# The place of two ScalarE Relus in a clip, and one or two PSUM banks for the expert output, in a gated mixture-of-experts block

## The chip, the cores and the metric

The kernel runs on one core of one Trainium2 chip. Its engines are TensorE (PE), VectorE (DVE), ScalarE (ACT), GpSimd (POOL) and SyncE (SP). The metric is the device time of one execution in microseconds. The kernel before takes 289.45 us, the median of three runs (289.12 to 289.92).

## The reference

The block adds two gated branches to `x` (16 sequences of 128 tokens, width 128). The first is cross attention with 16 heads of 8 channels. The second, where the change lies, is a mixture of 16 experts with the best 4 for each token:

```python
xn = xf * rsqrt(mean(xf*xf) + EPS) * norm_scale
gate_full = ...                      # softmax over the 4 largest of 16 logits, 0 for the other experts
h = einsum('th,ehd->etd', xn, w1) + b1[:, None, :]
a = minimum(h[..., ::2], LIMIT)      # LIMIT = 7, ALPHA = 1.702
b = clip(h[..., 1::2], -LIMIT, LIMIT)
s = a * sigmoid(ALPHA * a) * (b + 1.0)
y = einsum('eti,eih->eth', s, w2) + b2[:, None, :]
t = einsum('eth,te->th', y, gate_full)
x = x + tanh(g_ffn) * (normed_x + t)
```

All 16 experts are computed for all tokens, and the gates make the choice. A product in fp32 is made of three fp16 products: high by high, low by high, high by low.

## The kernel before, in words

The attention stage and the gates fill roughly the first 150 us. After them comes the expert stage. The 2048 tokens are cut into four groups of 512 (`n` from 0 to 3), and each group passes the 16 experts (`e`) in order; `k = 16 n + e` counts the passes. Each engine has its own list of instructions, written out in program order, and semaphores tie the lists together. No scheduler moves anything.

One expert pass goes through these steps:

- PE, `up(n, e)`: two products of three matmuls (L1083, L1084, L1085), each 128 by 512. The first makes `ha`, the input of SiLU; the second makes `hb`, the linear half. Their PSUM banks go round in threes, so `up(k)` waits until `gated` and `hid` of pass `k - 3` have been made.
- ACT, L602: SiLU of `ha`, in place.
- The clip of `hb`. For most passes DVE does its lower end in L902 and its upper end inside `hid`. For the experts in `CLIPS_BY_ACT` (1, 4, 6, 9, 12, 14) of groups 1 to 3, ACT does it by two Relus in place: `clip_top` (L577) and `clip_bottom` (L583), the second waiting for the first by the semaphore `clip_step`. These are called clipped passes here; there are 18.
- DVE: `gated` (L912) is SiLU capped and multiplied by the gate; `hid` (L922, or L919 in a clipped pass) multiplies it by the linear half. `hid` lies in SBUF in three slots, so it waits for `hidl` of pass `k - 3`.
- ACT, L571, `hidden_hi`: `hidh`, the fp16 high part. POOL, L424: `hidl`, the fp16 rest.
- PE, `down(n, e)`: three matmuls from `hidh` and `hidl` that add to `p_y`, the sum over the experts. In PE's list it stands three passes behind: after `up(n, e)` comes `down` of pass `k - 3` (`LAG = 3`).

ACT's list in pass `e` is: SiLU of `e`; in a clipped pass `clip_top`; `hidden_hi` of pass `k - 1`; in a clipped pass `clip_bottom`.

A group ends three passes into the next one. PE runs `down` of the last three experts behind `up` 0, 1 and 2 of the next group. ACT then copies `p_y` into `ysb` (`collect`, L588), ahead of SiLU of expert 3. In the kernel before there is one `p_y` bank, so `down(n, 0)`, behind `up(n, 3)`, waits for `ysb_ready`, that is, for that copy. After `down(n, 0)` come two matmuls for the bias `b2` (L1121, L1122). Ahead of `down(n, 2)` PE transposes `ysb` into the bank `p_out` (`tokens_out`, L1130, four transposes), DVE adds the result to the residual (`finish`, L894), and SP stores it. After the last group the same steps stand in `tail`.

Of the kernel before, what the change touches and what calls it, by code (L numbers as in the profile page):

```python
# [16 lines left out]
ACT = mybir.ActivationFunctionType  # L17
# [5 lines left out]
B, S, D = 16, 128, 128  # L23
H, DH = 16, 8
E, I, TOP = 16, 128, 4
GROUP = 4
N = GROUP * S
G = B // GROUP
# [12 lines left out]
HID_SLOTS = 4  # L41
# [9 lines left out]
def flamingo_block(nc, x, ctx_mem, seq_len, g_xattn, g_ffn, key_bias, norm_scale, wg, bg, w1, b1, w2, b2, out):  # L51
# [4 lines left out]
    with ExitStack() as stack:  # L56
        def sb(name, shape, dt=F32):
            return stack.enter_context(nc.sbuf_tensor(name, shape, dt))
# [4 lines left out]
        def sems(names):  # L63
            return [sem(n) for n in names.split()]

        def ring(name, shape, dt=F32, slots=2):
            return [sb(f"{name}{p}", shape, dt) for p in range(slots)]
# [4 lines left out]
        res = sb("res", [S, B * D])  # L72
        outb = sb("outb", [S, B * D])
# [5 lines left out]
        w2h = sb("w2h", [I, E * D], F16)  # L79
        w2l = sb("w2l", [I, E * D], F16)  # L80
        xh = sb("xh", [D, B * S], F16)
        xl = sb("xl", [D, B * S], F16)
        gT = sb("gT", [D, B * S], F16)
        lg = sb("lg", [S, B, E + TOP])

        idf = sb("idf", [S, S])
# [18 lines left out]
        out_scale = sb("out_scale", [S, 1])  # L105
# [10 lines left out]
        b2h = sb("b2h", [2 * E, D], F16)  # L116
        b2l = sb("b2l", [2 * E, D], F16)
# [36 lines left out]
        hidh = ring("hidh", [I, N], F16, HID_SLOTS)  # L154
        hidl = ring("hidl", [I, N], F16, HID_SLOTS)
        ysb = sb("ysb", [D, N])

        bank = [stack.enter_context(nc.psum_tensor(f"bank{n}", [128, 512], F32)) for n in range(8)]
# [13 lines left out]
        p_gate_rows = (bank[5][:, N // 2:N // 2 + S], bank[5][0:GROUP * E, N // 2 + S:N], bank[7][0:GROUP * E, N // 2:N // 2 + S])  # L172
        p_b1 = bank[7][:, 0:2 * E]

        p_g, p_y, p_out = bank[4:6], bank[6], bank[7]
        gates_dram = nc.dram_tensor("gates_dram", (E, B, S), F32, kind="Internal").ap()


# [18 lines left out]
        below_ready, expo_ready, gst_ready, gT_done, gT_ready, b1_T, b1_ready, b2hi_ready, b2_ready = sems(  # L197
            "below_ready expo_ready gst_ready gT_done gT_ready b1_T b1_ready b2hi_ready b2_ready")
# [4 lines left out]
        ysb_ready, oT_done, outb_ready, stored = sems("ysb_ready oT_done outb_ready stored")  # L203

        gate_rows_ready, gates_stored, b1top_ready, clip_step = sems("gate_rows_ready gates_stored b1top_ready clip_step")
# [4 lines left out]
        def p_ha(k):  # L210

            return bank[k % 2] if k < GATES_BY_PE else bank[(0, 1, 4)[(k - GATES_BY_PE) % RING]]

        def p_hb(k):

            return bank[2 + k % 2] if k < GATES_BY_PE else bank[(2, 3, 5)[(k - GATES_BY_PE) % RING]]
# [10 lines left out]
        def clipped_by_act(n, e):  # L227

            return n > 0 and e in CLIPS_BY_ACT

        def at(t, w=D):

            return bass.ds(t * w, w)
# [5 lines left out]
        def early(b, n):  # L239

            return isinstance(b, int) and b < n
# [191 lines left out]
        def _(act):  # L433
# [69 lines left out]
            def gate_rows_out(part):  # L503

                act.wait_ge(gT_done, part + 2)
                if part == 0:
                    nc.scalar.activation(gate_rows[0:GROUP * E, S:2 * S], p_gate_rows[1], ACT.Copy)
                    nc.scalar.activation(gate_rows[:, 0:S], p_gate_rows[0], ACT.Copy).then_inc(gate_rows_ready, 1)
                else:
                    act.wait_ge(gT_ready, 3)  # L510
                    nc.scalar.activation(gate_rows[0:GROUP * E, 2 * S:3 * S], p_gate_rows[2], ACT.Copy).then_inc(gate_rows_ready, 1)
# [54 lines left out]
            def hidden_hi(n, e):  # L566
                k = E * n + e
                act.wait_ge(hid_ready, k + 1)
                if not early(k, HID_SLOTS):
                    act.wait_ge(down_done, k + 1 - HID_SLOTS)  # L570
                nc.scalar.activation(hidh[e % HID_SLOTS][:, :], hid[k % RING][:, :], ACT.Copy).then_inc(hidh_ready, 1)  # L571

            def clip_top(n, e):

                k = E * n + e
                act.wait_ge(hb_done, k + 1)
                nc.scalar.activation(p_hb(k)[:, :], p_hb(k)[:, :], ACT.Relu, bias=b1top[:, e:e + 1],  # L577
                                     scale=-1.0).then_inc(clip_step, 1)

            def clip_bottom(n, e):  # L580

                act.wait_ge(clip_step, len(CLIPS_BY_ACT) * (n - 1) + CLIPS_BY_ACT.index(e) + 1)
                nc.scalar.activation(p_hb(E * n + e)[:, :], p_hb(E * n + e)[:, :], ACT.Relu, bias=span[:, 0:1],  # L583
                                     scale=-1.0).then_inc(lin_ready, 1)

            def collect(n):
                act.wait_ge(down_done, E * (n + 1))
                nc.scalar.activation(ysb[:, :], p_y[:, :], ACT.Copy).then_inc(ysb_ready, 1)  # L588

            def group(n, first):  # L590
                for e in range(E):
                    k = E * n + e
                    if e == LAG and not first:
                        collect(n - 1)
                    act.wait_ge(ha_done, k + 1)
                    if k < GATES_BY_PE:
                        if not early(k, 2):
                            act.wait_ge(gated_ready, k - 1)
                        target = silu[e % 2]
                    else:  # L600
                        target = p_ha(k)
                    nc.scalar.activation(target[:, :], p_ha(k)[:, :], ACT.Silu, bias=b1a[:, e:e + 1],  # L602
                                         scale=ALPHA / W_SCALE).then_inc(silu_ready, 1)
                    if clipped_by_act(n, e):
                        clip_top(n, e)
                    if e >= 1:
                        hidden_hi(n, e - 1)
                    elif not first:
                        hidden_hi(n - 1, E - 1)
                    if clipped_by_act(n, e):  # L610
                        clip_bottom(n, e)
                    if first and e == LAST_GATES + 2:
                        gate_rows_out(1)
                    if first and e + EARLY_EXPERTS < E:
                        expert_hi(e + EARLY_EXPERTS)

            def tail(n):
                hidden_hi(n, E - 1)
                collect(n)

            act.wait_ge(b1_ready, 1)
            act.wait_ge(b1top_ready, 1)
            run_groups(act, group, tail)


        @block.vector
        def _(dve):
# [263 lines left out]

            def finish(n):
                dve.wait_ge(oT_done, n + 1)
                nc.vector.scalar_tensor_tensor(outb[:, at(n, N)], p_out[:, :], out_scale[:, 0:1], res[:, at(n, N)],  # L894
                                               ALU.mult, ALU.add).then_inc(outb_ready, 1)

            def group(n, first):
                for e in range(E):
# [25 lines left out]
                    if e == LAG + 3 and not first:  # L924
                        finish(n - 1)
# [10 lines left out]
        def _(pe):  # L936
# [101 lines left out]
            for j in range(2):  # L1038
                last = nc.tensor.transpose(p_b1[:, j * E:(j + 1) * E], b1r[:, j:2 * I:2], idf[0:E, 0:E])
# [41 lines left out]
            def product(dst, wh, wl, ah, al, start, stop):  # L1081

                nc.tensor.matmul(dst, wh, ah, start=start, stop=False)  # L1083
                nc.tensor.matmul(dst, wl, ah, start=False, stop=False)  # L1084
                return nc.tensor.matmul(dst, wh, al, start=False, stop=stop)  # L1085
# [22 lines left out]
            def down(n, e):  # L1108
                k = E * n + e
                pe.wait_ge(hidl_ready, k + 1)  # L1110
                if early(k, E):
                    pe.wait_ge(w2lo_ready, k + 1)
                if e == 0 and not early(k, 1):
                    pe.wait_ge(ysb_ready, n)
                product(p_y[:, :], w2h[:, e * D:(e + 1) * D], w2l[:, e * D:(e + 1) * D], hidh[e % HID_SLOTS][:, :],
                        hidl[e % HID_SLOTS][:, :], e == 0, e == E - 1).then_inc(down_done, 1)
                if e == 0:

                    if n == G - 1:
                        pe.wait_ge(gT_ready, 3)  # L1120
                    nc.tensor.matmul(p_y[:, :], b2h[:, :], gT[0:2 * E, at(n, N)], start=False, stop=False)  # L1121
                    nc.tensor.matmul(p_y[:, :], b2l[:, :], gT[0:2 * E, at(n, N)], start=False, stop=False)  # L1122

            def tokens_out(n):

                pe.wait_ge(ysb_ready, n + 1)
                if not early(n, 1):
                    pe.wait_ge(outb_ready, n)
                for c in range(GROUP):
                    last = nc.tensor.transpose(p_out[:, c * S:(c + 1) * S], ysb[:, c * S:(c + 1) * S], idf[:, :])  # L1130
                last.then_inc(oT_done, 1)

            def group(n, first):
# [45 lines left out]
```

## Time and profile before

| | |
|---|---|
| runs | 289.12, 289.45, 289.92 us; median 289.45 |
| the profiled execution | 288.78 us |
| its span, first to last instruction | 287.0 us |
| busy share of the span | PE 83%, DVE 81%, ACT 72%, POOL 48% |
| mean granted TensorE clock | 0.86 of 2.4 GHz |

The profiled execution is 1.78 us longer than its span, and 0.67 us shorter than the median of the runs. PE is given as busy while a matmul is in flight, and matmuls overlap: a matmul row of 0.38 us is followed by the next one 0.22 us later. For PE the distance between two starts says more than the duration. DVE and ACT also start an instruction a little before the last one ends, so on these engines too the pitch from start to start is read. A remark in brackets behind a row is the idle time of the engine ahead of it and what ended it.

### The profile page before, as it was taken

To read this page: it belongs to the slowest core of one execution; us is meant where nothing else is said; L and a number is where in the kernel's file an instruction comes from. 1 tells how busy PE (TensorE), PEld (TensorE's weight loads), DVE (VectorE), ACT (ScalarE), POOL (GpSimd) and SP (SyncE) were. 2 spreads that over 40 slices of the span, in tenths; PEclk is the share of its full clock that TensorE was granted. 3 is DMA by queue.
4 is the path that set the end of the run, shared out by engine and by line. 5 is a ranking of instruction groups with operands and counts; after the bars stand their busy time and mean duration, and the time that the engine had idled before them with its cause. 6 is when DMAs were issued, how large, how long until landed. Compare 5 with 4: busy or idle time off the path is not lost.

```text
span 287.0 us, 5755 instructions
## 1 busy us (share of the span) xinstructions
PE 238.6 (83%) x1925; PEld 127.1 (44%) x1925; DVE 233.1 (81%) x632; ACT 205.6 (72%) x417; POOL 137.0 (48%) x188
## 2 busy tenths in 40 slices
PE   0558898978888898864799999899998999899963
PEld 0335565555655565543234333344434444244411
DVE  5866888898898997575999999878888887878861
ACT  3447777887787887544898876886877778777760
POOL 2942333333344443225177776455554565545550
PEclk9999997576657757555899999999999999999985
DMA  3557800000000000000089264433444364535001
GB/s 73 168 151 255 244 1 2 3 1 2 2 0 3 3 2 0 2 1 0 14 128 155 52 129 133 135 121 112 132 136 130 97 166 138 124 122 161 6 0 37
DMA packets 19022, 22.58 MB, mean 79 GB/s; under 512 B 2817, under 2 KB 11313, under 8 KB 18993
## 3 DMA queue, kind: packets, MB, share of 16 engines
q1 hardware_dynamic: 18416, 22.21, 29.4%
q8 instruction: 15, 0.25, 0.4%
q14 instruction: 15, 0.11, 0.1%
q10 hardware_dynamic: 576, 0.01, 0.1%
HBM read 21.03 MB, written 1.18 MB: 77 GB/s over the span
## 4 chain that ended last, share of the span: by engine, by line
DVE 39%; PE 31%; issue 11%; POOL 9%; ACT 7%; DMA 1%; POOLq 0%; DVEq 0%
DVE bank L902 7%; PE bank L993 7%; POOL hidl L424 6%; PE bank L957 5%; DVE gated L912 4%; PE bank L946 4%; DVE hid L922 4%; DVE bank L678 3%; ACT hidh L571 3%; PE bank L967 3%; PE bank L1083 2%; DVE q2T L726 2%; DVE hid L919 2%; PE bank L1002 2%; ACT bank L583 2%
## 5 line engine op out<-in xcount | busy, mean ns | idle before, releaser
L424 POOL TENSOR_TENSOR hidl<-hid,hidh 128x512 f16<-128x512 f32 x64 | 74.1, 1158 | 59.3 <-ACT hidh L571 59.3
L571 ACT ACTIVATE hidh<-hid 128x512 f16<-128x512 f32 x64 | 40.2, 629 | 25.6 <-DVE hid L922 20.1
L469 ACT ACTIVATE prob<-bank 128x512 f32<-128x512 f32 x64 | 38.0, 594 | 19.4 <-PE bank L978 18.8
L1083 PE MATMUL bank<-xh,w1h 128*128 128x512 f16 x128 | 49.0, 383 | 2.4 <-DVE hid L922 2.0
L1084 PE MATMUL bank<-xh,w1l 128*128 128x512 f16 x128 | 48.9, 382 | 0.0
L1085 PE MATMUL bank<-xl,w1h 128*128 128x512 f16 x128 | 48.8, 381 | 0.0
L678 DVE TENSOR_REDUCE bank<-bank 128x4 f32<-128x512 f32 x64 | 44.0, 693 | 4.1 <-PE bank L957 4.1
L602 ACT ACTIVATE bank<-bank,b1a 128x512 f32<-128x512 f32 x56 | 36.4, 650 | 3.6 <-PE bank L1085 3.6
L912 DVE SCALAR_TENSOR_TENSOR gated<-bank,call 128x512 f32<-128x512 f32 x56 | 38.1, 681 | 0.5 <-ACT bank L602 0.5
L902 DVE TENSOR_SCALAR bank<-bank,b1b 128x512 f32<-128x512 f32 x46 | 34.5, 750 | 0.0
L922 DVE SCALAR_TENSOR_TENSOR hid<-bank,gated 128x512 f32<-128x512 f32 x46 | 31.8, 692 | 1.6
L957 PE MATMUL bank<-kqT 27*128 27x128 f16 x256 | 26.4, 273 | 7.6 <-DVE bank L678 6.5
L978 PE MATMUL bank<-q2T,kqT 29*128 29x128 f16 x256 | 27.9, 274 | 4.3 <-DVE q2T L726 4.3
L358 POOL TENSOR_TENSOR rs<-v,neg_half 128x2 f32<-128x2 f32 x16 | 11.2, 700 | 42.3 <-DVE v L721 42.3
L1083 PE MATMUL bank<-hidh,w2h 128*128 128x512 f16 x64 | 24.8, 388 | 7.4 <-ACT ysb L588 3.7
L993 PE MATMUL bank<-prob,vst 128*32 128x128 f32 x512 | 30.0, 375 | 0.2 <-issue 0.2
L919 DVE SCALAR_TENSOR_TENSOR hid<-bank,gated 128x512 f32<-128x512 f32 x18 | 12.5, 692 | 15.6 <-ACT bank L583 15.6
L1085 PE MATMUL bank<-hidl,w2h 128*128 128x512 f16 x64 | 24.8, 387 | 0.0
L1084 PE MATMUL bank<-hidh,w2l 128*128 128x512 f16 x64 | 24.8, 387 | 0.0
L353 POOL TENSOR_TENSOR rs<-rs,neg_half 128x1 f32<-128x1 f32 x16 | 8.8, 551 | 33.2 <-DVE rs L649 33.2
L957 PEld LDWEIGHTS bank<-kqT 27*128 27x128 f16 x256 | 15.5, 114 | 18.9 <-DVE bank L678 14.8
L1083 PEld LDWEIGHTS bank<-xh,w1h 128*128 128x128 f16 x128 | 12.7, 100 | 21.2 <-DVE hid L922 3.6
(134 smaller groups left out, 447.5 us busy)
## 6 DMA issues: line engine op xcount, KB each, us to landing
call<-gates_dram SPq DMA_DIRECT2D x56, 256.0 KB, 3.3
call<-in_ctx_dram SPq DMA_DIRECT2D x16, 128.0 KB, 2.1
w1f<-in_L_ffn_w_dram SPq DMA_DIRECT2D x1, 2048.0 KB, 9.0
xall<-in_x_dram SPq DMA_DIRECT2D x16, 64.0 KB, 2.0
out_dram<-outb SPq DMA_DIRECT2D x4, 256.0 KB, 3.6
gates_dram<-gate_rows SPq DMA_DIRECT2D x16, 8.0 KB, 1.4
b2r<-in_L_ffn_b_dram SPq DMA_DIRECT2D x2, 8.0 KB, 3.0
len_i<-in_itok_Bx_dram ACTq DMA_DIRECT2D x1, 8.0 KB, 3.1
```

Of the source, the lines that this page charges most:

```text
L424: nc.gpsimd.tensor_tensor(hidl[e % HID_SLOTS][:, :], hid[k % RING][:, :], hidh[e % HID_SLOTS][:, :], ALU.subtract).then_inc(hidl_ready, 1)
L469: nc.scalar.activation(prob[par][:, i, :, :].rearrange("p j s -> p (j s)"), p_exp[i % 2][:, :], ACT.Exp).then_inc(prob_ready, 1)
L571: nc.scalar.activation(hidh[e % HID_SLOTS][:, :], hid[k % RING][:, :], ACT.Copy).then_inc(hidh_ready, 1)
L678: nc.vector.tensor_reduce(p_mx[:, max_row(i):H:NB], p_max[i % 2][:, :].rearrange("p (j s) -> p j s", s=S), AX_X, ALU.max).then_inc(max_rea ...
L902: nc.vector.tensor_scalar(p_hb(k)[:, :], p_hb(k)[:, :], b1b[:, e:e + 1], W_SCALE * (1.0 - LIMIT), ALU.add, ALU.max).then_inc(lin_ready, 1)
L912: nc.vector.scalar_tensor_tensor(gated[par][:, :], p_ha(k)[:, :], SILU_CAP, gates, ALU.min, ALU.mult).then_inc(gated_ready, 1)
L922: nc.vector.scalar_tensor_tensor(hid[k % RING][:, :], p_hb(k)[:, :], W_SCALE * (1.0 + LIMIT), gated[par][:, :], ALU.min, ALU.mult).then_in ...
L957: last = nc.tensor.matmul(p_max[i % 2][:, j * S:(j + 1) * S], kqT[par][r, 1, j, :], kqT[par][r, 0, j, :], start=True, stop=True)
L993: last = nc.tensor.matmul(p_pv[ROWS * j:ROWS * (j + 1), a, :], window, prob[par][:, i, j, :], start=k == 0, stop=k == 1)
L1083: nc.tensor.matmul(dst, wh, ah, start=start, stop=False)
L1084: nc.tensor.matmul(dst, wl, ah, start=False, stop=False)
L1085: return nc.tensor.matmul(dst, wh, al, start=False, stop=stop)
```

## The change

Two edits. The first moves `clip_bottom` on ACT: it now follows `clip_top` at once, ahead of `hidden_hi` of the pass before. The second makes `p_y` two banks, used in turn: group `n` adds up in bank 6 or 7 as `n` is even or odd. `p_out` goes; the transposes write into the bank that `ysb` was just copied from, and `finish` reads it there. The waits follow: `down(n, 0)` no longer waits for `ysb_ready`, but from group 2 on for `outb_ready` of the group that had the bank before; in group 1 it waits for the last gates, which used bank 7; `collect` waits until `ysb` has been transposed; the wait for the last gates ahead of the bias moves from group 3 to group 1.

```diff
-        p_g, p_y, p_out = bank[4:6], bank[6], bank[7]
+        p_g, p_y = bank[4:6], bank[6:8]
...
             def collect(n):
                 act.wait_ge(down_done, E * (n + 1))
-                nc.scalar.activation(ysb[:, :], p_y[:, :], ACT.Copy).then_inc(ysb_ready, 1)
+                if not early(n, 1):
+                    act.wait_ge(oT_done, n)
+                nc.scalar.activation(ysb[:, :], p_y[n % 2][:, :], ACT.Copy).then_inc(ysb_ready, 1)
...
                     if clipped_by_act(n, e):
                         clip_top(n, e)
+                        clip_bottom(n, e)
                     if e >= 1:
                         hidden_hi(n, e - 1)
                     elif not first:
                         hidden_hi(n - 1, E - 1)
-                    if clipped_by_act(n, e):
-                        clip_bottom(n, e)
...
-                nc.vector.scalar_tensor_tensor(outb[:, at(n, N)], p_out[:, :], out_scale[:, 0:1], res[:, at(n, N)],
+                nc.vector.scalar_tensor_tensor(outb[:, at(n, N)], p_y[n % 2][:, :], out_scale[:, 0:1], res[:, at(n, N)],
...
-                if e == 0 and not early(k, 1):
-                    pe.wait_ge(ysb_ready, n)
-                product(p_y[:, :], w2h[:, e * D:(e + 1) * D], w2l[:, e * D:(e + 1) * D], hidh[e % HID_SLOTS][:, :],
+                if e == 0 and n == 1:
+                    pe.wait_ge(gT_ready, 3)
+                    pe.wait_ge(gate_rows_ready, 2)
+                if e == 0 and n >= 2:
+                    pe.wait_ge(outb_ready, n - 1)
+                product(p_y[n % 2][:, :], w2h[:, e * D:(e + 1) * D], w2l[:, e * D:(e + 1) * D], hidh[e % HID_SLOTS][:, :],
                         hidl[e % HID_SLOTS][:, :], e == 0, e == E - 1).then_inc(down_done, 1)
                 if e == 0:
-                    if n == G - 1:
-                        pe.wait_ge(gT_ready, 3)
...
                 pe.wait_ge(ysb_ready, n + 1)
-                if not early(n, 1):
-                    pe.wait_ge(outb_ready, n)
                 for c in range(GROUP):
-                    last = nc.tensor.transpose(p_out[:, c * S:(c + 1) * S], ysb[:, c * S:(c + 1) * S], idf[:, :])
+                    last = nc.tensor.transpose(p_y[n % 2][:, c * S:(c + 1) * S], ysb[:, c * S:(c + 1) * S], idf[:, :])
```

On ACT, at the first clipped pass (expert 1 of group 1) and the first `collect`, the order before is this; a number behind `hid` or `hidh` is a slot, `waits` names the semaphores:

```order
L577 ACTIVATE bank2<-bank2,b1top 128x512 [waits hb_done]
L571 ACTIVATE hidh0<-hid1 128x512 [waits down_done,hid_ready]
L583 ACTIVATE bank2<-bank2,span 128x512 [waits clip_step]
L602 ACTIVATE bank1<-bank1,b1a 128x512 [waits ha_done]
L571 ACTIVATE hidh1<-hid2 128x512 [waits down_done,hid_ready]
L588 ACTIVATE ysb<-bank6 128x512 [waits down_done]
L602 ACTIVATE bank4<-bank4,b1a 128x512 [waits ha_done]
```

and with the change:

```order
L577 ACTIVATE bank2<-bank2,b1top 128x512 [waits hb_done]
L583 ACTIVATE bank2<-bank2,span 128x512 [waits clip_step]
L571 ACTIVATE hidh0<-hid1 128x512 [waits down_done,hid_ready]
L604 ACTIVATE bank1<-bank1,b1a 128x512 [waits ha_done]
L571 ACTIVATE hidh1<-hid2 128x512 [waits down_done,hid_ready]
L590 ACTIVATE ysb<-bank6 128x512 [waits down_done]
L604 ACTIVATE bank4<-bank4,b1a 128x512 [waits ha_done]
```

L583 has gone ahead of the L571 that makes `hidh` of the pass before, here as in the other 17 clipped passes; SiLU (L602, now L604) and the copy (L588, now L590) stand where they stood.

On PE, at the boundary from group 1 to group 2 (the last product of `up(2, 3)`, `down(2, 0)` and the bias), the order before:

```order
L1083 MATMUL bank2<-xh,w1h 128x512 [waits hid_ready]
L1084 MATMUL bank2<-xh,w1l 128x512
L1085 MATMUL bank2<-xl,w1h 128x512
L1083 MATMUL bank6<-hidh0,w2h 128x512 [waits ysb_ready,hidl_ready]
L1084 MATMUL bank6<-hidh0,w2l 128x512
L1085 MATMUL bank6<-hidl0,w2h 128x512
L1121 MATMUL bank6<-gT,b2h 128x512
L1122 MATMUL bank6<-gT,b2l 128x512
```

and with the change:

```order
L1084 MATMUL bank2<-xh,w1h 128x512 [waits hid_ready]
L1085 MATMUL bank2<-xh,w1l 128x512
L1086 MATMUL bank2<-xl,w1h 128x512
L1084 MATMUL bank6<-hidh0,w2h 128x512 [waits outb_ready,hidl_ready]
L1085 MATMUL bank6<-hidh0,w2l 128x512
L1086 MATMUL bank6<-hidl0,w2h 128x512
L1123 MATMUL bank6<-gT,b2h 128x512
L1124 MATMUL bank6<-gT,b2l 128x512
```

No matmul has moved. What the first matmul of `down` waits for is another semaphore. The matmul lines of the changed kernel carry numbers one or two higher. In groups 1 and 3 the bank named here is bank 7.

## Rows read from the trace of the kernel before

**Rows 1.** The page: its first line, and the granted TensorE clock in 40 slices.

```profile
span 287.0 us, 5755 instructions
...
PEclk9999997576657757555899999999999999999985
```

**Rows 2.** Waits from 181 to 287: who waited, for whom, us, times, longest.

```profile
DVE hid L919 <- ACT bank L583: 15.6, 18, 1.1
...
PE bank L1083 <- ACT ysb L588: 3.7, 3, 1.2
```

**Rows 3.** Timeline, second group boundary: start us, us, engine, line, operation, idle before.

```profile
214.61 0.38 PE L1085 MATMUL bank<-xl,w1h 128*128 128x512 f16 x1
...
215.51 0.58 ACT L588 ACTIVATE ysb<-bank 128x512 f32<-128x512 f32 x1
...
216.23 0.38 PE L1083 MATMUL bank<-hidh,w2h 128*128 128x512 f16 x1 [1.24 <-ACT ysb L588]
...
217.95 0.38 PE L1085 MATMUL bank<-xl,w1h 128*128 128x512 f16 x1
...
218.37 0.66 ACT L602 ACTIVATE bank<-bank,b1a 128x512 f32<-128x512 f32 x1 [0.78 <-PE bank L1085]
```

**Rows 4.** Timeline, passes 11 to 13 of group 1 (12 is clipped).

```profile
201.47 0.64 ACT L602 ACTIVATE bank<-bank,b1a 128x512 f32<-128x512 f32 x1
...
202.04 0.65 ACT L577 ACTIVATE bank<-bank,b1top 128x512 f32<-128x512 f32 x1
...
202.19 0.69 DVE L922 SCALAR_TENSOR_TENSOR hid<-bank,gated 128x512 f32<-128x512 f32 x1
...
202.91 0.63 ACT L571 ACTIVATE hidh<-hid 128x512 f16<-128x512 f32 x1 [0.23 <-DVE hid L922]
...
203.45 0.64 ACT L583 ACTIVATE bank<-bank,span 128x512 f32<-128x512 f32 x1
...
203.62 1.16 POOL L424 TENSOR_TENSOR hidl<-hid,hidh 128x512 f16<-128x512 f32 x1 [0.83 <-ACT hidh L571]
...
204.02 0.65 ACT L602 ACTIVATE bank<-bank,b1a 128x512 f32<-128x512 f32 x1
...
204.22 0.69 DVE L919 SCALAR_TENSOR_TENSOR hid<-bank,gated 128x512 f32<-128x512 f32 x1 [0.75 <-ACT bank L583]
...
204.83 0.75 DVE L902 TENSOR_SCALAR bank<-bank,b1b 128x512 f32<-128x512 f32 x1
...
205.49 0.68 DVE L912 SCALAR_TENSOR_TENSOR gated<-bank,call 128x512 f32<-128x512 f32 x1
...
206.21 0.69 DVE L922 SCALAR_TENSOR_TENSOR hid<-bank,gated 128x512 f32<-128x512 f32 x1
```

**Rows 5.** Timeline, first group boundary.

```profile
178.40 0.65 ACT L577 ACTIVATE bank<-bank,b1top 128x512 f32<-128x512 f32 x1
...
180.95 0.38 PE L1085 MATMUL bank<-xl,w1h 128*128 128x512 f16 x1
...
182.57 0.38 PE L1083 MATMUL bank<-hidh,w2h 128*128 128x512 f16 x1 [1.24 <-ACT ysb L588]
```

**Rows 6.** Timeline, the last experts of group 3 and the tail.

```profile
266.50 0.38 PE L1083 MATMUL bank<-hidh,w2h 128*128 128x512 f16 x1
...
274.05 0.38 PE L1085 MATMUL bank<-xl,w1h 128*128 128x512 f16 x1
...
276.16 0.75 DVE L902 TENSOR_SCALAR bank<-bank,b1b 128x512 f32<-128x512 f32 x1
...
278.96 1.15 POOL L424 TENSOR_TENSOR hidl<-hid,hidh 128x512 f16<-128x512 f32 x1 [0.83 <-ACT hidh L571]
...
280.17 0.61 PE L1083 MATMUL bank<-hidh,w2h 128*128 128x512 f16 x1 [0.52 <-POOL hidl L424]
...
281.67 0.60 ACT L588 ACTIVATE ysb<-bank 128x512 f32<-128x512 f32 x1 [2.79 <-PE bank L1085]
...
283.47 0.75 DVE L894 SCALAR_TENSOR_TENSOR outb<-bank,out_scale,res 128x512 f32<-128x512 f32 x1 [5.25 <-PE bank L1130]
```

More of the change, by code:

```diff
@@ L1112, in down @@
                     pe.wait_ge(w2lo_ready, k + 1)
-                if e == 0 and not early(k, 1):
-                    pe.wait_ge(ysb_ready, n)
-                product(p_y[:, :], w2h[:, e * D:(e + 1) * D], w2l[:, e * D:(e + 1) * D], hidh[e % HID_SLOTS][:, :],
+                if e == 0 and n == 1:
[4 more added lines that the diff above has]
+                product(p_y[n % 2][:, :], w2h[:, e * D:(e + 1) * D], w2l[:, e * D:(e + 1) * D], hidh[e % HID_SLOTS][:, :],
                         hidl[e % HID_SLOTS][:, :], e == 0, e == E - 1).then_inc(down_done, 1)
                 if e == 0:
-                    if n == G - 1:
-                        pe.wait_ge(gT_ready, 3)
-                    nc.tensor.matmul(p_y[:, :], b2h[:, :], gT[0:2 * E, at(n, N)], start=False, stop=False)
-                    nc.tensor.matmul(p_y[:, :], b2l[:, :], gT[0:2 * E, at(n, N)], start=False, stop=False)
+                    nc.tensor.matmul(p_y[n % 2][:, :], b2h[:, :], gT[0:2 * E, at(n, N)], start=False, stop=False)
+                    nc.tensor.matmul(p_y[n % 2][:, :], b2l[:, :], gT[0:2 * E, at(n, N)], start=False, stop=False)
             def tokens_out(n):
                 pe.wait_ge(ysb_ready, n + 1)
-                if not early(n, 1):
-                    pe.wait_ge(outb_ready, n)
                 for c in range(GROUP):
-                    last = nc.tensor.transpose(p_out[:, c * S:(c + 1) * S], ysb[:, c * S:(c + 1) * S], idf[:, :])
+                    last = nc.tensor.transpose(p_y[n % 2][:, c * S:(c + 1) * S], ysb[:, c * S:(c + 1) * S], idf[:, :])
                 last.then_inc(oT_done, 1)
```

## The prediction

> **What bounds the kernel now.** I first read the granted clock and then the busy shares by stage: the first 150 us run at a mixed clock and are not touched by the change, while the expert stage, from slice 21 on, shows 9 throughout, and only the last two slices fall to 8 and 5 [rows 1]. So a matmul's price is constant there. Its pitch comes from 36 starts in a row without a gap, the first at 266.50 and the last at 274.05 [rows 6]: 7.55 us over 35 steps, 0.2157 us each. An expert pass has nine matmuls, so PE needs 1.94 us for one, and 3.88 us for two.
>
> Next I read the waits of that stage. Two of them belong to the lines of the change [rows 2]: PE for the copy of the expert output, 3 times, 1.2 us each; and DVE's `hid` of a clipped pass for the second Relu, 18 times, 15.6 us in all. Which of the two sets the end? The timeline at the second boundary answers: PE starts its last matmul of `up(2, 3)` at 214.61 and the next one at 216.23, and right behind it ACT is found waiting 0.78 us for PE [rows 3]. Around it PE steps at its pitch. So PE is the bound of a group, but for its stop at each boundary.
>
> DVE is the other half of the story. From `hid` of pass 11 (202.19) to `hid` of pass 13 (206.21) it takes 4.02 us [rows 4], a little more than PE's 3.88. A clipped pass should be cheap for DVE, since L902 is left out, but it sits idle 0.75 us for the second Relu. So within a group DVE falls behind PE, and PE's stop lets it catch up. This decides how the two edits add: with the stop gone, DVE must be faster too.
>
> **The second Relu, part by part.** In a clipped pass before: SiLU 201.47, `clip_top` 202.04, `hidh` of the pass before 202.91 (0.72 after its `hid` at 202.19), `clip_bottom` 203.45, `hid` 204.22 [rows 4]. The Relu thus waits for DVE's last `hid`. With the change it starts behind `clip_top`, and the chain `hid` to `hidh` to `clip_bottom` to `hid` is cut. How far behind `clip_top` no row shows, since `hidden_hi` always stands between. From below: ACT's pitch for two instructions with nothing between them to wait for, 0.57 (203.45 to 204.02). From above: the 0.65 that `clip_top` lasts and the 0.13 by which DVE starts behind the end of `clip_bottom` (203.45 + 0.64 to 204.22), together 0.78. I take 0.70: the duration 0.65 and 0.05, near the 0.04 that DVE needs between two of its own instructions, of which one needs the other's result (205.49 + 0.68 to 206.21).
>
> What queues behind it: `hidden_hi` of the pass before, then POOL's `hidl`, then PE's `down`. Count from the start of the last matmul of `up(k)`. A result of PE is seen 0.42 later (217.95 to 218.37 [rows 3]). Then 0.70, then 0.57 for `clip_bottom`, 0.71 from `hidh` to `hidl` (202.91 to 203.62), 1.16 for `hidl` [rows 4], 0.06 to PE (278.96 + 1.15 to 280.17 [rows 6]): 3.62. PE wants it 19 matmuls later, behind `down(k-3)`, `up(k+1)`, `down(k-2)` and `up(k+2)`: 4.10. So 0.48 is left and the delay of `hidh` is hidden, as long as ACT is not late itself.
>
> Is DVE quick enough? By the pitches of rows 4: L902 to L912 0.66, L912 to L922 0.72, `hid` to the next 0.61; 1.99 for a plain pass, 1.33 for a clipped one. Ten and six of them with a `finish` of 0.75 [rows 6] are 28.6 us a group. ACT: 16 times SiLU and `hidh` (0.57 and 0.54), 6 times 0.70 and 0.57, a copy of 0.58: 26.0. PE: 146 matmuls at 0.2157, 31.5, and the transposes. Both have 3 us or more to spare, so they follow PE.
>
> **The two banks.** Three boundaries cost PE 1.62 from start to start instead of 0.22 (214.61 to 216.23 [rows 3]; 180.95 to 182.57 [rows 5]; the third the same), 1.40 each, 4.20 in all. What is late next is `hidl` of pass `16 n`. At the first boundary DVE still lags from group 0, which has no clipped pass: `clip_top` starts at 178.40 [rows 5], and 0.70 + 0.57 + 0.71 + 1.16 + 0.06 brings `hidl` to PE at 181.60. PE is ready at 180.95 + 0.22 = 181.17. So 0.43 stays. At the other two the 0.48 of slack holds, and nothing stays. PE's term: 4.20 - 0.43 = 3.77 us.
>
> **The tail.** The last `hb` is seen at 274.05 + 0.42 = 274.47, but DVE begins the last L902 only at 276.16 [rows 6], 1.69 late. With the change, pass 62 is clipped and follows PE: its `hb` is seen 1.94 earlier, then 0.70, 0.77 (203.45 to 204.22) and 0.61, so that L902 begins 0.14 behind the last `hb`. From there to the last `down` the 4.01 us stay (276.16 to 280.17). Tail's term: 1.69 - 0.14 = 1.55 us.
>
> The rest is put at nothing: the transposes and `finish` are of the same size in another bank; the new waits for `outb_ready`, the gates and `oT_done` ask for work that ended most of a group earlier. Bounds for these: no row shows a cost or a gain from the bank alone.
>
> **The sum.** 3.77 + 1.55 = 5.3 us. The span goes from 287.0 [rows 1] to 281.7, and the profiled execution from 288.78 to 283.5. The median of the runs is 0.67 above that execution, so the runs should show 289.45 - 5.3 = **284.1 us**. The bounds 0.57 and 0.78 for the two Relus change the first boundary and the tail, two places, by 0.13 and 0.08 each: 283.9 to 284.3.
>
> **The rivals.**
>
> Only the banks count. If the second Relu behind the first frees DVE less than the rows say, DVE keeps its 4.02 for two passes: 32.2 for 16, and 0.58 for the copy that ACT puts in, 32.7 a group. A group takes 33.66 now (182.57 to 216.23 [rows 3, 5]). It saves 0.9 to 1.0 three times, 2.8 us, and nothing in the tail: 286.6. For it: DVE's idle time is also ACT's, which waits for `hid`. Against it: the sum of DVE's pitches, 28.6. Chance 0.14.
>
> The clock stays up in the tail. Before, the last `down` and the transposes run at half clock: 0.61 for a matmul instead of 0.38 [rows 6], slice 40 at 5 [rows 1]. For it: the stops of 1.24 at the boundaries left the clock at 9 [rows 1, 3], and PE's waits in the tail get shorter, since DVE no longer trails. Against it: PE still waits there for each of its last three `down`. At full clock the last `down`, 1.50 until its copy starts (280.17 to 281.67), would take 2 x 0.2157 + 0.42 = 0.85, and the four transposes half of the 1.2 that lie between the end of the copy (281.67 + 0.60) and `finish` at 283.47: 1.2 us more in all, 282.9. Chance 0.17.
>
> No gain. PE's stop is then only moved: it waits for `hidl` as long as it did for the copy, as ACT and DVE take the same time for a group as before. Price nothing: 289.4. Against it stands ACT's wait of 0.78 for PE right behind the stop [rows 3]: there the stop reaches them, not the other way. Chance 0.06. The Trainium skill (TensorE: Matmul & The Clock Gate, in the section HAM oscillation — how this bites in real kernels) tells of a thin matmul kernel to which a second PSUM buffer gave no further gain; by that, 289.4. The 1.24 us of waiting in rows 3, with work ready behind it, speak against carrying it over.
>
> Slower. ACT runs its list in order, and a `clip_bottom` that waits holds `hidden_hi`, and so POOL and PE. The price is 18 times what the wait takes beyond the 0.48 of slack. It eats the gain from 0.48 + 5.3/18 = 0.78 on top of 0.70, when the second Relu starts 1.48 behind the first; at 1.6 it costs 18 x 0.42 = 7.6, and the kernel takes 291.7. Nothing near speaks for it: the largest handover in these rows is 0.13 behind the end of an instruction of 0.65. Chance 0.04.
>
> **How the numbers follow.** The forecast has 0.59, the rivals 0.14, 0.17, 0.06 and 0.04. The predicted time is the forecast's, 284.1. The range takes in the clock's case and most of that of the banks alone, 282.5 to 286.9. About 0.3%, or 0.9 us, is what a measurement of this kernel can tell from no change. Forecast, clock and banks lie beyond it on the fast side, 0.90; no gain 0.06; slower 0.04.
>
> **What would show it.** PE's wait for `ysb` gone from the list of waits, and at the first boundary a wait of about 0.4 for `hidl` in its place; the groups 32.3 apart (33.66 - 1.40) in place of 33.66; DVE's wait of 15.6 for the second Relu nearly gone; `clip_bottom` 0.70 behind `clip_top`; the last L902 within 0.2 of the last `hb`. It would be wrong if PE stops inside a group for `hidl`, if the Relus are more than 0.8 apart, or if the groups are still 33 us apart.

## The result, and the profile after

The changed kernel takes 282.27 us, the median of six runs (281.36 to 284.30), against 289.61 us for the kernel before in the same set of runs: a ratio of 0.9749, interval 0.9717 to 0.9780. The forecast was 284.1 us with a range of 282.5 to 286.9. It had the direction and most of the size, but the time lies below the range.

Matmul lines of the changed kernel are one higher than before (L1084 to L1086), SiLU is L604, the copy L590, the lower clip L903, `hid` of a clipped pass L920, `finish` L895. Its page and its waits from 176 us on:

```profile
span 281.1 us, 5755 instructions
...
PEclk9999999997577575655699999999999999999998
```

```profile
POOL hidl L424 <- ACT hidh L571: 42.3, 32, 2.4
DVE hid L920 <- ACT bank L583: 8.8, 14, 0.8
ACT hidh L571 <- DVE hid L923: 8.0, 14, 1.2
ACT bank L604 <- PE bank L1086: 7.9, 19, 1.0
...
PE bank L1084 <- POOL hidl L424: 2.2, 4, 1.0
```

The wait of PE for the copy [rows 2] is no longer in the list. ACT now waits 19 times for PE, as SiLU follows the matmuls, which the prediction had; it waits as long for DVE's `hid`, 14 times. DVE's wait for the second Relu has gone from 15.6 us [rows 2] only to 8.8, not to nearly nothing; PE, which from there on stops only at the first boundary and in the tail, is not held by it inside the groups. PEclk stays at 9 to the last slice but one and ends in 8, where it ended in 8 and 5 [rows 1]. The timeline of the changed kernel at the first boundary, at the second, and in the tail:

```profile
179.17 0.65 ACT L577 ACTIVATE bank<-bank,b1top 128x512 f32<-128x512 f32 x1
179.85 0.66 ACT L583 ACTIVATE bank<-bank,span 128x512 f32<-128x512 f32 x1
...
181.73 0.38 PE L1086 MATMUL bank<-xl,w1h 128*128 128x512 f16 x1
...
182.35 0.39 PE L1084 MATMUL bank<-hidh,w2h 128*128 128x512 f16 x1 [0.24 <-POOL hidl L424]
...
214.30 0.38 PE L1086 MATMUL bank<-xl,w1h 128*128 128x512 f16 x1
...
214.52 0.38 PE L1084 MATMUL bank<-hidh,w2h 128*128 128x512 f16 x1
...
270.84 0.38 PE L1086 MATMUL bank<-xl,w1h 128*128 128x512 f16 x1
...
271.41 0.75 DVE L903 TENSOR_SCALAR bank<-bank,b1b 128x512 f32<-128x512 f32 x1
...
275.43 0.39 PE L1084 MATMUL bank<-hidh,w2h 128*128 128x512 f16 x1 [0.99 <-POOL hidl L424]
...
276.29 0.60 ACT L590 ACTIVATE ysb<-bank 128x512 f32<-128x512 f32 x1 [2.14 <-PE bank L1086]
...
277.63 0.75 DVE L895 SCALAR_TENSOR_TENSOR outb<-bank,out_scale,res 128x512 f32<-128x512 f32 x1 [4.15 <-PE bank L1130]
```

At the first boundary 0.62 us lie between two starts of PE where it was 1.62 [rows 5]; at the second 0.22, as at any other place, where it was 1.62 [rows 3]. In the tail L903 starts 0.57 behind the last matmul of `up`, where it was 2.11 [rows 6], and 0.86 us after the last `down` its copy starts, where it was 1.50 [rows 6].

For all that follows one stretch is the yardstick, the expert stretch: from the first matmul of `up(0, 0)` to the end of the span. Everything the change touches lies in it. The span is given to 0.1 us only, so differences of less than that are taken from two rows of the timeline: from the same matmul to the start of the last `finish`, the column beside it. This repeats to 0.01 us in the two traces of the changed kernel. The attention stage ahead of it does not repeat: the first expert matmul started between 135.9 and 138.2 us in the traces of this study.

| kernel | first expert matmul, us | span, us | expert stretch, us | to the last `finish`, us | runs, median us (ratio, interval) |
|---|---|---|---|---|---|
| before | 136.30 | 287.0 | 150.70 | 147.17 | 289.61 |
| before, second trace | 138.22 | 288.4 | 150.18 | 146.68 | 290.19, one run |
| after | 137.09 | 281.1 | 144.01 | 140.54 | 282.27 (0.9749, 0.9717 to 0.9780) |
| after, second trace | 137.88 | 281.9 | 144.02 | 140.55 | 283.38 (0.9792, 0.9746 to 0.9838) |
| banks only | 137.48 | 284.6 | 147.12 | 143.63 | 285.63 (0.9870, 0.9816 to 0.9923) |
| Relu only | 137.79 | 282.2 | 144.41 | 140.97 | 283.58 (0.9807, 0.9761 to 0.9853) |
| after, group 3 with the late Relu | 137.10 | 283.8 | 146.70 | 143.21 | 284.88 (0.9846, 0.9804 to 0.9888) |
| before, tail filled | 137.11 | 286.6 | 149.49 | 146.04 | 288.42 (0.9967, 0.9938 to 0.9997) |
| after, one copy between the Relus | 137.15 | 283.3 | 146.15 | 142.65 | 285.08, one run |
| after, two copies between | 137.70 | 291.4 | 153.70 | 150.19 | 293.17, one run |
| after, clips in group 0 | 136.37 | 280.4 | 144.03 | 140.50 | 282.96 (0.9784, 0.9736 to 0.9831) |
| the same, last `hidl` on DVE | 135.87 | 279.4 | 143.53 | 140.00 | 282.86 (0.9767, 0.9725 to 0.9810) |

One of the six executions of the kernel with clips in group 0 took 341.97 us, at a mean granted clock of 0.644, far from the other five (281.69 to 283.97), and is left out of its row.

So the change is worth 147.17 - 140.54 = 6.63 us in the two profiled executions. The 7.3 us between the two medians hold 0.7 us more. The scatter of the attention stage is large enough for that, but the runs without a trace do not show where theirs lies; the second set of runs gives 6.6 between its medians (289.94 and 283.38).

### The profile page after: what moved, and what is told of

The parts are those of the page before. It is cut to its first block, busy times and chain, and to the rows that moved or that the text cites. A ratio compares the mean times of both kernels' runs of the same rounds, so it can differ in the third digit from the quotient of the medians.

```text
span 281.1 us, 5755 instructions
## 1 busy us (share of the span) xinstructions
PE 238.6 (85%) x1925; PEld 128.6 (46%) x1925; DVE 233.4 (83%) x632; ACT 206.7 (74%) x417; POOL 136.0 (48%) x188
## 4 chain that ended last, share of the span: by engine, by line
PE 56%; DVE 27%; issue 6%; POOL 5%; ACT 2%; DMA 1%; POOLq 0%; SPq 0%; DVEq 0%; ACTq 0%
PE bank L1084 10%; PE bank L1086 10%; PE bank L1085 10%; PE bank L994 8%; PE bank L958 5%; PE bank L947 4%; DVE bank L903 3%; DVE bank L679 3%; PE bank L968 3%; DVE q2T L727 2%; PE bank L1003 2%; POOL hidl L424 2%; DVE x1s L706 2%; DVE bank L698 2%; DVE gated L908 2%
## 5 line engine op out<-in xcount | busy, mean ns | idle before, releaser
L424 POOL TENSOR_TENSOR hidl<-hid,hidh 128x512 f16<-128x512 f32 x64 | 73.3, 1158 | 54.6 <-ACT hidh L571 54.6
L1084 PE MATMUL bank<-xh,w1h 128*128 128x512 f16 x128 | 49.0, 383 | 2.4 <-DVE hid L923 2.0
L571 ACT ACTIVATE hidh<-hid 128x512 f16<-128x512 f32 x64 | 40.1, 626 | 13.9 <-DVE hid L923 13.6
L1086 PE MATMUL bank<-xl,w1h 128*128 128x512 f16 x128 | 48.8, 381 | 0.0
L604 ACT ACTIVATE bank<-bank,b1a 128x512 f32<-128x512 f32 x56 | 36.6, 654 | 8.3 <-PE bank L1086 7.9
L903 DVE TENSOR_SCALAR bank<-bank,b1b 128x512 f32<-128x512 f32 x46 | 34.5, 749 | 0.0
L923 DVE SCALAR_TENSOR_TENSOR hid<-bank,gated 128x512 f32<-128x512 f32 x46 | 31.8, 691 | 1.6
L958 PE MATMUL bank<-kqT 27*128 27x128 f16 x256 | 27.2, 281 | 6.7 <-DVE bank L679 5.6
L979 PE MATMUL bank<-q2T,kqT 29*128 29x128 f16 x256 | 28.7, 282 | 4.1 <-DVE q2T L727 4.1
L994 PE MATMUL bank<-prob,vst 128*32 128x128 f32 x512 | 31.1, 387 | 0.2 <-issue 0.2
L1084 PE MATMUL bank<-hidh,w2h 128*128 128x512 f16 x64 | 24.4, 381 | 3.0 <-POOL hidl L424 2.9
L1086 PE MATMUL bank<-hidl,w2h 128*128 128x512 f16 x64 | 24.3, 379 | 0.0
L1084 PEld LDWEIGHTS bank<-xh,w1h 128*128 128x128 f16 x128 | 12.7, 100 | 21.2 <-DVE hid L923 3.6
L994 PEld LDWEIGHTS bank<-prob,vst 128*32 128x32 f32 x512 | 17.3, 145 | 6.4 <-issue 4.2
```

Source lines behind the costliest of these rows:

```text
L424: nc.gpsimd.tensor_tensor(hidl[e % HID_SLOTS][:, :], hid[k % RING][:, :], hidh[e % HID_SLOTS][:, :], ALU.subtract).then_inc(hidl_ready, 1)
L903: nc.vector.tensor_scalar(p_hb(k)[:, :], p_hb(k)[:, :], b1b[:, e:e + 1], W_SCALE * (1.0 - LIMIT), ALU.add, ALU.max).then_inc(lin_ready, 1)
L958: last = nc.tensor.matmul(p_max[i % 2][:, j * S:(j + 1) * S], kqT[par][r, 1, j, :], kqT[par][r, 0, j, :], start=True, stop=True)
L994: last = nc.tensor.matmul(p_pv[ROWS * j:ROWS * (j + 1), a, :], window, prob[par][:, i, j, :], start=k == 0, stop=k == 1)
```

## Experiments

Two theories stood at the start: the stretch's 6.6 us are PE's stops, DVE's lag in the tail and the clock of the tail, and the clock follows from the shorter waits; the rival was that the clock of the tail is chance. Beside it, the share of each edit was to be found.

### Each edit alone

Banks only: the changed kernel with `clip_bottom` put back behind `hidden_hi`.

```diff
                         clip_top(n, e)
-                        clip_bottom(n, e)
                     if e >= 1:
                         hidden_hi(n, e - 1)
                     elif not first:
                         hidden_hi(n - 1, E - 1)
+                    if clipped_by_act(n, e):
+                        clip_bottom(n, e)
```

> Two banks in turn, the second Relu at its old place. Theory: the Relu sets DVE's pace of 4.02 us for two passes, so groups come down only to about 32.7 us, PE finds hidl late inside the groups, and the tail stays as before with the clock at half: 286.6 us, 1% faster than before. Rival: the banks alone carry the three boundaries (4.0 us): 285.5 us, and no wait for hidl inside a group.

Relu only: the kernel before with `clip_bottom(n, e)` right behind `clip_top(n, e)`, and nothing else.

> The second Relu behind the first, one bank as before. Theory: ACT, no longer held by hid, starts the copy as soon as the last down of the group is seen, while up(n, 3) still runs, so the stop is gone at the second and third boundary and about 0.8 us is left at the first; groups of 32.2 us, tail as in the changed kernel: 282.7 us, within 0.5 of it. Rival: the stop of 1.40 us needs the second bank to go: three of them stay, 286.4 us.

Waits from 170 us on, first of the kernel with the banks only (matmul lines two higher than before), then of the one with the Relu only (one lower):

```profile
PEld bank L1085 <- POOL hidl L424: 17.5, 35, 1.7
DVE hid L921 <- ACT bank L583: 13.5, 18, 0.8
```

```profile
ACT bank L602 <- PE bank L1084: 8.3, 19, 1.0
PEld bank L1082 <- POOL hidl L424: 7.9, 10, 1.5
```

With the banks only, PE's weight loads wait 35 times for `hidl`; the groups are 32.69 us apart (the starts of the first bias matmul), against 33.66 before and 32.16 in the changed kernel, and the last L902 starts 2.28 us behind the last `up` matmul. DVE's old pace is the limit, as the rival of the prediction had it: 32.7 a group, 2.8 us in all; up to `finish` the kernel gains 3.54, of which 0.64 is the last `down` at full clock. What the group has beyond DVE's 4.02 for two passes is not the copy on ACT, as the rival had it, but DVE's own `finish`, which stands behind `hid` of expert 6: from there to the next `hid` it takes 2.64 us, elsewhere 1.98 to 2.04. With the Relu only the groups are 32.16 apart and only the first boundary differs from the changed kernel: PE stops 0.84 us there instead of 0.40. So the Relu alone is worth 6.20 us (147.17 - 140.97), the banks on top of it 0.43; the banks alone are worth 3.54. The theory holds for both, but for the full clock of the last `down` with the banks only. Either edit removes the stop of 1.40 us at the second and third boundary. With the banks it is given back, since DVE's pace then sets the group; with the Relu it is gone because ACT, no longer held by a `hidden_hi` that waits for `hid`, comes to its copy in time. The second boundary, first before, then with the Relu only:

```profile
213.32 0.38 PE L1085 MATMUL bank<-hidl,w2h 128*128 128x512 f16 x1
...
214.97 0.63 ACT L571 ACTIVATE hidh<-hid 128x512 f16<-128x512 f32 x1 [0.28 <-DVE hid L919]
```

```profile
214.13 0.38 PE L1084 MATMUL bank<-hidl,w2h 128*128 128x512 f16 x1
...
214.85 0.59 ACT L588 ACTIVATE ysb<-bank 128x512 f32<-128x512 f32 x1
...
215.43 0.38 PE L1084 MATMUL bank<-xl,w1h 128*128 128x512 f16 x1
215.65 0.38 PE L1082 MATMUL bank<-hidh,w2h 128*128 128x512 f16 x1
```

Before, the last matmul of the group's last `down` starts at 213.32, but the copy only at 215.51 [rows 3], 2.19 later: SiLU and a `hidden_hi` that waits for `hid` of the clipped pass stand ahead of it. With the Relu only the copy starts 0.72 behind that matmul, while `up(2, 3)` still runs, and the next `down` follows at the usual 0.22.

### The clock of the tail

The changed kernel again, and the kernel before again:

> The changed kernel once more. Theory: 282.3 us again, and the granted clock at 1.00 through the last down and the transposes, since PE waits there 0.6 to 1.4 us at a time instead of 1.2 to 1.6. Rival: the clock of the tail is chance; then this look may show it at half, with 1.2 us more behind the last hidl.

> The kernel before once more. From the first matmul of the experts to the end of the span it took 150.70 us. Theory: 150.7 again, the clock at half for the last two downs and the transposes, 1.50 us from the last down to the copy and 1.80 from the copy to finish. Rival (chance decides the clock of the tail): 1.2 us less, with 0.86 and 1.34.

The changed kernel with the second Relu late in group 3 only:

```diff
                     if clipped_by_act(n, e):
                         clip_top(n, e)
+                    if clipped_by_act(n, e) and not late(n, e):
                         clip_bottom(n, e)
...
+                    if clipped_by_act(n, e) and late(n, e):
+                        clip_bottom(n, e)
```

Here `late` is true where `n` is 3.

> The changed kernel, but in group 3 the second Relu stands at its old place. Theory: groups 1 and 2 keep 32.2 us, group 3 lets DVE fall behind, the last L903 starts some 1.5 us behind the last hb, PE waits longer in the tail and its clock falls to half: 1.5 + 1.2 us more than the changed kernel, 285.0 us. Rival (the clock has nothing to do with the longer waits): 1.5 us more, 283.8 us, clock at 1.00 in the tail.

The kernel before with matmuls that keep PE busy while it waits in the tail; nothing reads their result.

```diff
+            def filler(count):
+                for _ in range(count):
+                    nc.tensor.matmul(p_out[:, :], w1h[:, 0:I], xh[:, 0:N], start=True, stop=True)
             def tail(n):
+                pe.wait_ge(outb_ready, n)
                 for e in range(E - LAG, E):
+                    filler(5)
                     down(n, e)
+                filler(2)
                 tokens_out(n)
```

> The kernel before, with matmuls into the free bank p_out in PE's waits of the tail: five ahead of each of the last three downs, two ahead of the transposes. Nothing reads them. Theory (PE's waiting lowers the clock, and this costs 1.2 us): the clock stays at 1.00, 0.86 us from the last down to the copy and 1.34 to finish, the stretch from the first expert matmul to the end 149.5 instead of 150.7 us. Rival: the clock falls in the tail for another reason, and nothing changes or the filling matmuls delay the downs: 150.7 or more.

PE in stretches of 2 us of the tail: busy time (matmuls), granted clock, DMA share and GB/s. First the kernel before, then the changed one, then the one with group 3 late, then the filled one:

```profile
276.00:278.00 2.00, 0.82 (x3) 1.00 0.00 0
278.00:280.00 2.00, 1.46 (x3) 0.53 0.00 0
280.00:282.00 2.00, 1.46 (x3) 0.50 0.00 0
```

```profile
274.00:276.00 2.00, 1.01 (x6) 1.00 0.00 0
276.00:278.00 2.00, 0.91 (x6) 1.00 0.00 0
```

```profile
274.00:276.00 2.00, 0.96 (x3) 0.89 0.00 0
276.00:278.00 2.00, 0.99 (x3) 0.50 0.00 0
```

```profile
278.00:280.00 2.00, 1.85 (x9) 1.00 0.00 0
280.00:282.00 2.00, 1.93 (x10) 1.00 0.00 0
```

Before, PE starts 1.2 us later than at its pitch at 276.15 and 1.4 later at 278.19; about 278 the clock falls from 2.4 to 1.2 GHz, and the last two `down` and the transposes run at half. In the changed kernel it stays at 1.00 to 278, where PE has finished; in its second trace too the last `down` and the transposes take 0.86 and 1.34. With group 3 late the old tail is back, lag (2.11), clock and all: 143.21 - 140.54 = 2.67 us, where 2.7 was expected. With PE kept busy the old tail runs at full clock with its lag unchanged (2.10): 146.04 up to `finish`, 1.13 us less than 147.17, where 1.2 was expected; 0.86 from the last `down` to its copy and 1.34 to `finish`, the same as in the changed kernel. So the clock of the tail is worth 1.1 us, and keeping PE busy kept it. The second trace of the kernel before shows a limit to this: its clock fell for the last two `down` as well (1.50 to the copy), but was up again for the transposes (1.34 to `finish`), and up to `finish` it is 0.49 shorter. With the banks only, starts as late (1.3 to 1.4 beyond the pitch) left both last `down` at full clock and only the transposes at half (1.80). So where in such a tail the clock turns does vary. That it turns was seen in all four tails in which the last lower clip started 2.1 us or more behind the last `up` matmul and nothing filled PE's waits, and in none of the eight others. Why it turned at different matmuls in the four stays open.

### How late the second Relu may come

The changed kernel with one, or two, copies on ACT between the two Relus, into tiles that nobody reads:

```diff
+            def idle_copies():
+                for tile in spare:
+                    nc.scalar.activation(tile[:, :], w1f[:, 0:N], ACT.Copy)
...
                         clip_top(n, e)
+                        idle_copies()
                         clip_bottom(n, e)
```

> The changed kernel with one copy on ACT, of 512 columns into a tile that nobody reads, between the two Relus: the second then starts about 1.12 us behind the first instead of 0.69. Theory by the slack of 0.48 us in front of down: the 0.43 us are hidden within the groups and show at the first boundary and in the tail, 0.9 us in all: 144.9 us from the first expert matmul to the end, against 144.0. Rival (ACT's list itself is the limit: two passes take it 2.77 + 1.12 = 3.89, PE 3.88, so lost time is never made good): 2 us or more, 146.2 us.

> Two copies that nobody reads between the two Relus: the second starts about 1.62 us behind the first. By the slower rival of the prediction, 18 x (0.93 - 0.48) = 8 us and 1.8 at the first boundary and in the tail: 154 us from the first expert matmul to the end, more than the 150.7 of the kernel before. By ACT's list, which one copy showed to be the limit: a pair of passes takes it 2.77 + 1.62 = 4.39 against PE's 3.88, six times a group, 9 us in three groups, and the same 1.8: 154 to 155. Rival (DVE's old pace of 4.02 comes back and no more): 150.7.

The second Relu started 1.08 to 1.11 us behind the first with one copy, and 1.60 to 1.63 with two, instead of 0.69. The waits from 170 us on, with one copy, then with two:

```profile
PE bank L1090 <- POOL hidl L425: 4.1, 8, 1.0
ACT bank L609 <- PE bank L1092: 2.5, 6, 0.6
```

```profile
PE bank L1091 <- POOL hidl L425: 10.3, 19, 1.6
```

With one copy the groups were 32.59 us apart and the stretch 146.15: 2.1 us lost for a delay of 0.4, within the 0.48 that the prediction had called slack. The number is that of the rival of this run, but the rows show another mechanism, and ACT still waits six times for PE. The 0.43 in each group is one stop, at the `down` of expert 8, whose `hidh` stands behind the Relus of pass 9:

```profile
195.34 0.38 PE L1092 MATMUL bank<-xl,w1h 128*128 128x512 f16 x1
...
196.29 0.65 ACT L578 ACTIVATE bank<-bank,b1top 128x512 f32<-128x512 f32 x1
...
199.86 0.39 PE L1090 MATMUL bank<-hidh,w2h 128*128 128x512 f16 x1 [0.26 <-POOL hidl L425]
```

The first Relu of pass 9 starts 0.95 behind the last matmul of its `up` (in the changed kernel 0.54, at passes 4, 6, 12 and 14 with the copy 0.41 to 0.42). So the delay of pass 6 is still there: DVE, with `finish` behind `hid` of expert 6, has not caught up (`hid` of expert 7 starts 3.00 behind the last matmul of its `up`, 2.60 in the changed kernel), and pass 9 adds its own 0.4. In group 2 of the changed kernel `hidl` of expert 8 is ready 0.37 us ahead of PE, and 0.48 or more ahead behind the other clipped passes; two delays of 0.4 less 0.37 are the stop. With two copies the stretch is 153.70, 3.0 us over the kernel before; 154 was expected. So the slower rival of the prediction is a real mechanism; its sum and that by ACT's list came to the same 154, and this run does not choose between them. On a straight line between the two measured points the gain would be used up with the second Relu about 1.4 us behind the first, an estimate; the prediction had 1.48.

### A version that goes further

Two places were left: PE's stops in group 0, and POOL's 1.15 us in the chain of the tail.

```diff
+CLIPS_FIRST = (12, 14)
...
-            return n > 0 and e in CLIPS_BY_ACT
+            return e in (CLIPS_BY_ACT if n > 0 else CLIPS_FIRST)
```

The count that `clip_bottom` waits for goes up by these two passes.

> The changed kernel, and ACT does the clip in passes 12 and 14 of group 0 too. Theory: DVE is the limit of group 0 (PE stops there for hidl, 0.1 to 0.5 us at a time, and 0.4 at the first boundary); two plain passes fewer let it catch up, the stops behind pass 12 and the one at the boundary go: 0.9 us less, 143.1 us from the first expert matmul to the end against 144.0. Rival (ACT is as full as DVE in group 0): nothing, 144.0.

On top of this, POOL leaves out pass 63, and DVE makes its `hidl` ahead of the last `finish`:

```diff
+            def last_lo(n):
+                k = E * G - 1
+                dve.wait_ge(hidh_ready, k + 1)
+                dve.wait_ge(hidl_ready, k)
+                nc.vector.tensor_tensor(hidl[k % HID_SLOTS][:, :], hid[k % RING][:, :], hidh[k % HID_SLOTS][:, :],
+                                        ALU.subtract).then_inc(hidl_ready, 1)
+                finish(n)
```

> As clips_g0, and DVE, which is idle there, makes the last hidl in place of POOL. Theory: POOL's 1.15 us stand in the chain of the tail, DVE takes about 0.7: 0.4 us less than clips_g0, 142.7 us. Rival (DVE is not quicker at this subtraction of two SBUF tiles): the same as clips_g0.

The clips in group 0 gave nothing: the stop at the first boundary went, and one of 0.51 ahead of it too, but a single stop of 1.25 us took their place, 34 us into the stretch. The expectation was wrong, and the number is its rival's. DVE did catch up, as the theory had it: `hid` of expert 15 starts 2.01 us behind the last matmul of its `up`, instead of 4.03. But the stop is at the `down` of expert 11, whose `hidh` (169.97) now stands behind the two Relus of pass 12 (168.71 and 169.38). The last `hidl`, in the timeline of the second kernel:

```profile
272.92 0.69 DVE L939 TENSOR_TENSOR hidl<-hid,hidh 128x512 f16<-128x512 f32 x1 [0.69 <-ACT hidh L574]
...
273.67 0.39 PE L1095 MATMUL bank<-hidh,w2h 128*128 128x512 f16 x1 [0.48 <-DVE hidl L939]
```

DVE takes 0.69 us for what took POOL 1.15, and up to `finish` the kernel is 0.50 shorter, where 0.4 was expected. Of the kernels run this one has the shortest stretch, 0.5 us below the changed one; the medians, 282.86 beside 282.27 and 283.38, cannot tell them apart.

## Why the prediction was right or wrong, point by point

- *What bounds the kernel.* Right. PE is the bound of a group in the changed kernel; before, DVE catches up in PE's stops, and with the banks only its pace was the bound. The groups came out 32.16 us apart, 32.3 predicted.
- *The second Relu.* Right: 0.68 to 0.70 behind the first, 0.70 taken. Its cost: the 0.48 of slack came out at 0.48 or more behind the clipped passes of group 2, but at 0.37 for expert 8, and a delay there adds to that of pass 6, as one extra copy showed. At 0.69 no stop came of it.
- *The two banks, 3.77 us.* The size is right, to 0.23: from the first `up` matmul to the last, 137.75 before (136.30 to 274.05) and 133.75 after (137.09 to 270.84), 4.00. The rest of 0.40 at the first boundary was forecast as 0.43. The name on the term is wrong: with the Relu alone all but 0.43 of the gain was there, and with the banks alone 3.54 in all. The prediction asked what the banks remove, not what made the copy late; that the size came out all the same is luck: both edits were made at once.
- *The tail, 1.55 us.* The lag is right: L903 0.15 us behind the last `hb`, 0.14 forecast, so 1.54 gained, and 4.02 from there to the last `down`, 4.01 forecast.
- *The clock of the tail.* **This is the step that failed.** The forecast kept the tail's pace as it was, at half clock, and put the full clock beside it as a rival with a chance of 0.17, though the same working said that PE's waits there would shrink. It happened: 0.64 us between the last `down` and its copy, 0.46 from there to `finish`, 1.1 in the two profiled executions. The rival's price, 1.2, was right to 0.1, and so was its time, 282.9, to within the scatter.
- *The range.* It ended 0.4 below the time of that rival. The runs of the changed kernel alone spread from 281.36 to 284.30, and no allowance for this was in it. With the clock's 1.1 and PE's 0.2 the sum is 6.6, or 282.8; the last 0.5 to the 282.27 that was measured is put down to the attention stage, which the change does not touch and which scatters by more than that, but no trace shows it for these runs.
- *The rivals.* Only the banks count: not what happened, but right in pace and time of that half alone, 32.69 us a group for 32.7, with `finish` in the place of the copy. No gain: fell. The Trainium skill's account of a second PSUM buffer without further gain [The Trainium skill, TensorE: Matmul & The Clock Gate, HAM oscillation — how this bites in real kernels] was set aside because of the 1.24 us of wait. For this kernel it is close to right once the Relu is early: the second bank then adds 0.43 us of 6.63. Slower: not reached, but two copies showed the mechanism.

## What to carry to other kernels

When a buffer's wait stops the bounding engine, look at why the one who frees it comes late before adding a second buffer: here the late engine was held by an unrelated wait at the head of its list, and moving one instruction past that wait gave 6.2 us by itself, the second buffer alone 3.5 and on top of the move 0.4. A tail in which the matmul engine waits should be priced at both clock levels, and if the change shortens those waits, the full clock is the likelier case. Slack that is counted for one instruction alone is too large where an earlier delay has not been made good: at pass 9 the delay of pass 6 came on top of its own.

## What was not expected of the hardware

The attention stage ran slower where the granted TensorE clock was higher. Busy time of PE, PE weight loads, DVE, ACT and POOL, then the granted clock, in the same 20 us of the kernel before, first the profile shown ahead of the prediction, then its second trace:

```profile
60.00:80.00 20.00, 17.07 (x239) 11.66 (x235) 17.68 (x64) 15.97 (x36) 7.74 (x17) 0.67 0.01 2
```

```profile
60.00:80.00 20.00, 18.54 (x233) 12.67 (x231) 17.11 (x61) 15.44 (x33) 7.14 (x17) 1.00 0.01 1
```

At a granted clock of 0.67 PE is busy for 17.07 us, at 1.00 for 18.54, with fewer matmuls. The same 36 of DVE's first reductions (L678), four for a sequence, took 61.25 us in the first (40.59 to 101.84) and 63.48 in the second (40.66 to 104.14), and the first expert matmul started at 136.30 and 138.22. All twelve traces agree: the first expert matmul came at 135.87 to 136.37 where the mean clock of the execution was 0.856 to 0.862, at 137.09 to 137.15 where it was 0.883 to 0.897, and at 137.48 to 138.22 where it was 0.906 to 0.944. The runs say the same: in the later sets, executions of the kernel before with a mean clock of 0.88 or less took 287.4 to 289.4 us, those with 0.926 or more 290.1 to 290.9. This is the scatter to which the last 0.5 us of the miss is put down. Why the stage is slower where the clock is higher, and which of the two follows from the other, was not tried.
